# Small on-chip copies issued by SyncE, turned items at fixed places, first blocks of a chunk transposed later

## The chip, the cores and the metric

One core of one Trainium2 chip. Time is device microseconds of that core, from the start of the program to its end. Engines are TensorE (PE), VectorE (DVE), ScalarE (ACT), GpSimd (POOL) and SyncE (SP).

## What is computed

2048 samples, 32 embedding tables with 64 columns. For each of the 496 pairs of fields a 64 by 64 matrix joins the two embeddings; the 496 numbers and 16 dense features go through a small MLP.

```python
e = jnp.stack([tbl_0[ids[:, 0]], ..., tbl_31[ids[:, 31]]], axis=1)    # 2048 x 32 x 64
p, q = e[:, row], e[:, col]                                          # 496 pairs
z = jnp.einsum('bni,oni,bno->bn', p, kernel, q)
h = jnp.concatenate([z, dense_ctx], axis=1)                          # 512
h = jnp.maximum(h @ W_top1 + b_top1, 0.0)                            # 512
h = jnp.maximum(h @ W_top2 + b_top2, 0.0)                            # 256
y = h @ W_top3                                                       # 1
```

All of it in float32. The kernel splits each operand of a matmul into a rounded high part and a low rest and adds three products.

## The kernel before, in words

The batch is cut into 8 chunks of 256 samples. A chunk is 62 *items* (table `ITEMS`), each four pairs' worth of work or, for a *turned* item, sixteen (8 fields times two groups, for 128 samples). All engines run the same list, item by item, `g` counting through all chunks (`TOTAL` = 496).

**GpSimd** gathers rows of the tables, 64 indirect DMAs a chunk, in eight blocks of four fields ("fours"). Blocks 0 and 1 land in `nat`, which has two halves by the chunk's parity, the other six in a ring of four in `landing`.

**TensorE** for each item: `contract(g)` makes `t_ps` from the kernel steps and the fields, 12 matmuls of 256 columns, or 6 of 512 for a turned item. It writes one of three slots, so it waits until the product of item g-3 is made (L469, `T_SLOTS`). Where `units_at(g)` says so (about every four ordinary items) it sums the products of four ordinary items with a selector matrix into `z_ps` (`sum_unit`). Where `FOUR_AT` says so it transposes one block of four fields into `x_ps` (`transpose_four`). The table holds eight places in a chunk; the first three, which are negative, lie in the chunk before. `FIRST_ITEM[q]` is the first item that needs the split of block q, and `contract` waits there for `lo_made`. The sums of the last unit of a chunk stand at item 2 of the next, between `contract` of item 2 and the transposition of block 3, behind `add_nat`, which adds the turned items' results and waits until all twelve are summed.

**VectorE** multiplies `t_ps` by the other field of each pair, `multiply(g)`, 128 x 1024 an item, into one of eight `product` slots. Behind that it computes the low parts: `split_four` stands two items behind the place in `FOUR_AT` (in chunk 0, for blocks 0 to 4, at the place itself).

**ScalarE** copies `x_ps` to `xt` and rounds it to `x_hi` (`take_four`), copies `z_ps` to `z_stage` (`take_block`), and sums the product of each turned item, 32 instructions in two groups, three and four places behind the item (`sum_nat`, L602). It also issues `fill_xe`: six DMAs that copy fields from `xt` to `xe` in another arrangement, for the one item of every two blocks that pairs fields inside them (`("x1", p)`, `multiply` waits for `xe_made` there, L732). `xe` has one buffer. The places are in `XE_AT`.

The order of ScalarE within one `g` is: `take_four`, `fill_xe`, `take_block`, `sum_nat`.

**SyncE** loads the kernel in 16 parts (`load_k`, each from the fourth on waits for a split), stores `z_stage` (`finish_block(c, b)`, two a chunk, b = 1 after item 2 of the next chunk) and waits for the store to land. After the second of an odd chunk it issues sixteen DMAs of one row of dense features each (L382). In the last chunk it also loads the MLP's weights and `z`.

The turned items stand at 4, 6, 10, 13, 18, 21, 26, 31, 37, 43, 50 and 57. The item that reads `xe` is 2, 14, 33 and 54. `FIRST_ITEM` is 0, 0, 3, 7, 15, 23, 34, 46.

Of the kernel before, what the change touches and what calls it, by code (L numbers as in the profile page):

```python
# [11 lines left out]
P = 128  # L12
B, FIELDS, D = 2048, 32, 64
# [3 lines left out]
CHUNK = 256  # L17
CHUNKS = B // CHUNK
TILES = CHUNK // P
M = FIELDS // 2  # L20
FOURS = M // 2
# [15 lines left out]
NAT_FOURS = NAT_TWOS // 2  # L37
NAT_FIELDS = 2 * NAT_TWOS

NAT_PLACES = {2: (1, 3), 3: (3, 6), 4: (3, 6), 5: (3, 8), 6: (3, 9), 7: (4, 11)}  # L40
ITEMS = []
FIRST_ITEM = []
for q in range(FOURS):
    FIRST_ITEM.append(len(ITEMS))
    a, b, p = 2 * q, 2 * q + 1, q // 2
    if q in NAT_PLACES:
        rows = [(("row", b, k), ("row", b, k + 1)) for k in range(0, NAT_TWOS, 2)]
        rows += [(("row", a, k), ("row", b, k)) for k in range(NAT_TWOS, a)]
    else:
        rows = [(("row", a, k), ("row", b, k)) for k in range(a)]  # L50
    inner = [(("x1", p, None), ("x2", p, None))] if q % 2 else []
    at = len(rows) // 2 if q == FOURS - 1 else len(rows)
    items = [(("x3", p - 1, None), ("x3", p, None))] if q % 4 == 3 else []
    items += rows[:at] + inner + rows[at:]
    for t, place in enumerate(NAT_PLACES.get(q, ())):
        items.insert(place, ("nat", a, t))
    ITEMS += items
N_ITEMS = len(ITEMS)
TOTAL = CHUNKS * N_ITEMS
STANDARD = [j for j, item in enumerate(ITEMS) if item[0] != "nat"]  # L60
NAT = [j for j, item in enumerate(ITEMS) if item[0] == "nat"]
UNITS = len(STANDARD) // 2
# [4 lines left out]
def steps_of(j):  # L67
    if ITEMS[j][0] == "nat":
        return [("row", ITEMS[j][1], k) for k in range(NAT_TWOS)]
    return list(ITEMS[j])  # L70
# [4 lines left out]
for j, item in enumerate(ITEMS):  # L75
    if item[0] != "nat":
        K_ORDER += steps_of(j)
    elif item[2] == 0:
        at = len(K_ORDER) // 4 * 4
# [30 lines left out]
def inner_item(p):  # L110
    return ITEMS.index((("x1", p, None), ("x2", p, None)))
# [37 lines left out]
BATCHES = [range(u, min(u + 2, UNITS)) for u in range(0, UNITS, 2)]  # L149


FOUR_AT = (-14, -9, -4, 2, 10, 18, 26, 34)
FIRST_FOUR_AT = (-1, -1, 2, 6, 14, 18, 28, 40)


XE_AT = (-4, 8, 20, 42)
FIRST_XE_AT = (-1, 8, 20, 42)


K_FIRST = 5  # L160
K_BEHIND_FOUR = (10, 12, 14, 16)
K_AHEAD = 3
# [12 lines left out]
def placed(table, first_table, g):  # L175
    return [(c, q) for c in range(CHUNKS) for q in range(len(table))
            if g == c * N_ITEMS + table[q] and c or g == first_table[q] and not c]


def fours_at(g):  # L180
    return placed(FOUR_AT, FIRST_FOUR_AT, g)


def xe_at(g):
    return placed(XE_AT, FIRST_XE_AT, g)


def is_nat(g):
    return g >= 0 and ITEMS[g % N_ITEMS][0] == "nat"
# [54 lines left out]
def build(nc, ids, dense_t, tables, kern, w1, b1, w2, b2, w3, out):  # L244
# [3 lines left out]
    with ctx:  # L248
        def sem(name):
            return ctx.enter_context(nc.semaphore(name))  # L250

        def sb(name, shape, dt=F32, on=ctx):
            return on.enter_context(nc.sbuf_tensor(name, shape, dt))
# [18 lines left out]
        xt = sb("xt", [P, M, CHUNK], F32, pair_phase)  # L272
        xe = sb("xe", [P, XE, CHUNK], F32, pair_phase)
# [3 lines left out]
        nat = sb("nat", [P, 2, TILES, NAT_FIELDS, D], F32, pair_phase)  # L277
# [36 lines left out]
        hi_made = sem("hi_made")  # L314
        lo_made = sem("lo_made")
        xe_made = sem("xe_made")
        t_done = sem("t_done")
        products_done = sem("products_done")
# [45 lines left out]
        @block.sync  # L364
        def _(sp):
            def load_k(n):
                if n >= K_AHEAD:
                    sp.wait_ge(k_split_done, n - K_AHEAD + 1)
                sp.dma_start(k_part(k_raw, n),
                             kern[n, :, :min(8, NS - 8 * n), :]).then_inc(k_loaded[n], 16)  # L370

            def finish_block(c, b):
                w, part = divmod(c, 2)
                n = c * BLOCKS + b
                sp.wait_ge(z_copied, n + 1)
                sp.dma_start(z_dram[w, 2 * b:2 * b + 2, :, part * CHUNK:(part + 1) * CHUNK].rearrange("s p n -> p s n"),
                             z_stage[:]).then_inc(z_stored, 16)
                sp.wait_ge(z_stored, (n + 1) * 16)
                if part:
                    for n, (rows, row) in enumerate(DENSE_ROWS):  # L380
                        if rows // 2 == b:
                            sp.dma_start(z_dram[w, rows, row:row + 1, :], dense_t[n:n + 1, w * WIDE:(w + 1) * WIDE])\  # L382
                              .then_inc(dense_stored, 16)

            def load_z(w):
                sp.wait_ge(dense_stored, 16 * DENSE * (w + 1))
                sp.dma_start(z_raw[:, w], z_dram[w].rearrange("b p n -> p b n")).then_inc(z_loaded[w], 16)

            rows = ids.rearrange("(t p) f -> p t f", p=P)
            sp.dma_start(ids_sb[:, :TILES, :], rows[:, :TILES, :]).then_inc(ids_loaded[0], 16)  # L390
            for n in range(K_PARTS):
                load_k(n)
                if n == 3:
                    sp.dma_start(ids_sb[:, TILES:, :], rows[:, TILES:, :]).then_inc(ids_loaded[1], 16)
            sp.dma_start(b1_sb[:], b1.rearrange("(p m) -> p m", p=P)).then_inc(small_loaded, 16)
            sp.dma_start(b2_sb[:], b2.rearrange("(p m) -> p m", p=P)).then_inc(small_loaded, 16)
            sp.dma_start(w3_sb[:], w3.rearrange("(p m) -> p m", p=P)).then_inc(small_loaded, 16)
            for c in range(CHUNKS):
                for b in range(BLOCKS):
                    finish_block(c, b)  # L400
                    if c == CHUNKS - 1 and b == 0:
                        sp.wait_ge(t_done, c * N_ITEMS + mlp_items)
                        sp.dma_start(w1_raw[:], w1.rearrange("(k p) n -> p k n", p=P)).then_inc(w_loaded, 16)
                        sp.dma_start(w2_raw[:], w2.rearrange("(k p) n -> p k n", p=P)).then_inc(w_loaded, 16)
                        for w in range(WIDES - 1):
                            load_z(w)
            load_z(WIDES - 1)
            sp.wait_ge(y_made, 1)
            sp.dma_start(out.rearrange("(c n) o -> c (n o)", c=WIDES), y_sb[0:97:32, :]).then_inc(y_stored, 16)
            sp.wait_ge(y_stored, 16)  # L410
# [33 lines left out]
        def _(pe):  # L444
# [21 lines left out]
            def contract(g):  # L466
# [3 lines left out]
                if c == 0:  # L470
                    pe.wait_ge(k_split_done, max(K_PLACE[step] for step in steps_of(j)) // 8 + 1)
                if j in FIRST_ITEM:
                    pe.wait_ge(lo_made, c * FOURS + max(q for q in range(FOURS) if FIRST_ITEM[q] == j) + 1)
                halves = (slice(0, D), slice(D, P))
# [99 lines left out]
        def _(act):  # L574
# [28 lines left out]
                if group:  # L603
                    last.then_inc(nat_summed, 1)

            def fill_xe(c, p):
                a, b = 4 * p, 4 * p + 2
                act.wait_ge(hi_made, c * FOURS + 2 * p + 2)
                if c or p:

                    act.wait_ge(products_done, (c * N_ITEMS if p else (c - 1) * N_ITEMS) + inner_item((p - 1) % 4) + 1)
                low, high = slice(0, D), slice(D, P)
                act.dma_start(xe[low, 0, :], xt[high, b, :]).then_inc(xe_made, 16)
                act.dma_start(xe[low, 2, :], xt[low, b, :]).then_inc(xe_made, 16)
                act.dma_start(xe[high, 0::2, :], xt[high, b + 1:b + 2, :].broadcast_to([D, 2, CHUNK])).then_inc(xe_made, 16)  # L615
                act.dma_start(xe[low, 1::2, :], xt[low, a + 1:a + 2, :].broadcast_to([D, 2, CHUNK])).then_inc(xe_made, 16)  # L616
                act.dma_start(xe[high, 1, :], xt[low, a, :]).then_inc(xe_made, 16)  # L617
                act.dma_start(xe[high, 3, :], xt[high, a, :]).then_inc(xe_made, 16)  # L618

            def take_block(n):  # L620
                act.wait_ge(summed, last_unit(n) + 1)
                if n:
# [19 lines left out]
            for g in range(-1, TOTAL):  # L642
                for c, q in fours_at(g):
                    take_four(c, q)
                    while c == 0 and q < len(K_BEHIND_FOUR) and done < K_BEHIND_FOUR[q]:
                        round_k(done)
                        done += 1
                for c, p in xe_at(g):
                    fill_xe(c, p)
                if block_at(g) is not None:  # L650
                    take_block(block_at(g))
                for group in range(2):
                    if is_nat(g - 3 - group):
                        sum_nat(g - 3 - group, group)
                if g - (CHUNKS - 1) * N_ITEMS in PIECE_ITEMS:
                    round_piece(PIECE_ITEMS.index(g - (CHUNKS - 1) * N_ITEMS))
# [162 lines left out]
```

## Time and profile before

| | us |
|---|---|
| runs shown, median of 3 | 818.34 (814.87 to 820.5) |
| profiled execution | 826.06 |
| its span | 824.3 |
| TensorE busy | 729.7 (89%) |
| VectorE busy | 653.1 (79%) |
| ScalarE busy | 500.2 (61%) |
| GpSimd busy | 494.2 (60%) |

The mean granted clock of TensorE is 0.977 of full speed. A row of a timeline gives start, duration, engine, line, operation and tiles; in brackets stands how long the engine was idle before it and who ended that. Busy time of PE is modelled at the ends of matmuls. ACTq and SPq are the DMA issues on the queues of ScalarE and SyncE.

### The profile page before, as it was taken

Reading aid. Unit: us, or ns where it says so; the run is one execution under the profiler, and the core shown is the slowest. Engines: PE = TensorE matmul, PEld = TensorE weight load, DVE = VectorE, ACT = ScalarE, POOL = GpSimd, SP = SyncE. Lnnn points to the kernel's source line nnn. Section 1 sums busy time; section 2 is a strip of 40 time slices with the busy share of each in tenths; the row PEclk is TensorE's granted clock in tenths of the full one; section 3 lists DMA queues with packets and bytes.
Section 4 is the critical chain, followed back from the end, with each engine's and each line's share of the span. In section 5 each row is a group of like instructions: output and inputs, shape, how many; then the busy total and the mean of one; then the engine's idle time right before and its main releaser. Section 6 shows DMA issues by size and latency. Waiting matters only on the chain.

```text
span 824.3 us, 20763 instructions
## 1 busy us (share of the span) xinstructions
PE 729.7 (89%) x7600; PEld 489.2 (59%) x7600; DVE 653.1 (79%) x605; ACT 500.2 (61%) x3281; POOL 494.2 (60%) x518
## 2 busy tenths in 40 slices
PE   0277999989998998899989999899989999979998
PEld 0255666656656665656655666466656666556886
DVE  3576998989898896899798989789889988976321
ACT  4346845866577635875477558665686468654542
POOL 7777777777777777777677757774777550000000
PEclk9978999999999999999999999999999999989999
DMA  7721122222232222212222222221322221160100
GB/s 232 229 66 44 38 65 65 55 53 66 53 69 52 66 51 68 55 30 62 67 59 44 66 52 61 53 66 43 68 54 66 47 61 27 27 244 15 52 0 1
DMA packets 50334, 53.43 MB, mean 65 GB/s; under 512 B 16436, under 2 KB 37428, under 8 KB 50232
## 3 DMA queue, kind: packets, MB, share of 16 engines
q0 software_dynamic: 16384, 16.81, 9.6%
q10 hardware_dynamic: 19456, 16.79, 8.6%
q1 hardware_dynamic: 14392, 18.50, 6.9%
q8 instruction: 60, 0.98, 0.5%
q14 instruction: 42, 0.34, 0.1%
HBM read 31.07 MB, written 4.33 MB: 43 GB/s over the span
## 4 chain that ended last, share of the span: by engine, by line
PE 37%; ACT 28%; DVE 11%; issue 9%; ACTq 9%; POOL 3%; DMA 2%; DVEq 0%; SPq 0%
ACT product L602 24%; PE t_ps L491 12%; DVE product L736 10%; PE z_ps L505 10%; PE x_ps L461 3%; PE t_ps L481 3%; POOL nat L438 2%; ACTq L618 2%; ACT x_hi L590 2%; ACTq L617 2%; PE t_ps L540 2%; PE t_ps L542 2%; PE t_ps L541 2%; ACTq L616 2%; ACTq L615 1%
## 5 line engine op out<-in xcount | busy, mean ns | idle before, releaser
L736 DVE TENSOR_TENSOR product<-t_ps,xt 128x1024 f32<-128x1024 f32 x368 | 431.9, 1216 | 64.3 <-PE t_ps L491 63.2
L438 POOL DMA_INDIRECT landing<-tbl,ids_sb x384 | 367.7, 958 | 140.0 <-issue 113.7
L602 ACT ACTIVATE product<-product 128x64 f32<-128x64 f32 x1536 | 368.2, 244 | 97.0 <-DVE product L736 77.8
L491 PE MATMUL t_ps<-x_hi,k_hi 64*128 64x256 f32 x1600 | 255.9, 315 | 41.4 <-DVE product L736 21.8
L602 ACT ACTIVATION_READ_ACCUMULATOR product<-product 128x1 f32 x1536 | 291.7, 190 | 0.0
L491 PEld LDWEIGHTS t_ps<-x_hi,k_hi 64*128 64x128 f32 x1600 | 156.2, 190 | 136.2 <-DVE product L736 74.2
L491 PE MATMUL t_ps<-x_hi,k_lo 64*128 64x256 f32 x1600 | 230.9, 283 | 0.0
L491 PE MATMUL t_ps<-x_lo,k_hi 64*128 64x256 f32 x1600 | 230.7, 283 | 0.0
L505 PE MATMUL z_ps<-product,selector 128*32 128x512 f32 x1600 | 197.2, 609 | 0.3 <-DVE product L736 0.3
L491 PEld LDWEIGHTS t_ps<-x_hi,k_lo 64*128 64x128 f32 x1600 | 157.1, 191 | 1.1
L491 PEld LDWEIGHTS t_ps<-x_lo,k_hi 64*128 64x128 f32 x1600 | 157.1, 191 | 0.0
L438 POOL DMA_INDIRECT nat<-tbl,ids_sb x128 | 125.8, 983 | 40.1 <-issue 38.4
L585 ACT ACTIVATE xt<-x_ps 128x512 f32<-128x512 f32 x64 | 37.8, 590 | 140.9 <-PE x_ps L461 140.9
L736 DVE TENSOR_TENSOR product<-t_ps,nat 128x1024 f32<-128x1024 f32 x96 | 116.7, 1216 | 4.7 <-ACT product L602 3.8
L505 PEld LDWEIGHTS z_ps<-product,selector 128*32 128x32 f32 x1600 | 41.6, 110 | 81.6 <-issue 44.8
L702 DVE TENSOR_TENSOR x_lo<-xt,x_hi 128x512 fp32r<-128x512 f32 x64 | 43.9, 686 | 20.4 <-ACT x_hi L590 19.2
L481 PE MATMUL t_ps<-k_hi,x_hi 64*128 64x512 f32 x192 | 43.6, 449 | 3.0 <-DVE product L736 2.9
L736 DVE TENSOR_TENSOR product<-t_ps,xe 128x1024 f32<-128x1024 f32 x32 | 39.0, 1220 | 7.6 <-DMA xe<-xt 4.9
L481 PE MATMUL t_ps<-k_lo,x_hi 64*128 64x512 f32 x192 | 38.9, 401 | 0.0
L481 PE MATMUL t_ps<-k_hi,x_lo 64*128 64x512 f32 x192 | 38.3, 395 | 0.0
L461 PEld LDWEIGHTS x_ps<-identity,landing 128*128 128x128 f32 x192 | 21.0, 145 | 28.1 <-issue 20.5
L590 ACT ACTIVATE x_hi<-x_ps 128x512 fp32r<-128x512 f32 x64 | 37.6, 587 | 0.0
(45 smaller groups left out, 401.7 us busy)
## 6 DMA issues: line engine op xcount, KB each, us to landing
xe<-xt ACTq DMA_DIRECT2D x128, 64.0 KB
xe<-xt ACTq DMA_DIRECT2D x64, 128.0 KB
k_raw<-kern SPq DMA_DIRECT2D x15, 512.0 KB, 4.6
landing<-tbl,ids_sb POOLq DMA_INDIRECT x384
z_scratch<-z_stage SPq DMA_DIRECT2D x16, 256.0 KB
z_raw<-z_scratch SPq DMA_DIRECT2D x4, 1024.0 KB, 9.9
nat<-tbl,ids_sb POOLq DMA_INDIRECT x128, 2.4
z_scratch<-dense_t SPq DMA_DIRECT2D x64, 2.0 KB
```

Of the source, the lines that this page charges most:

```text
L438: pool.indirect_dma_start(out=to[:, t, a, :], out_offset=None, in_=tables[f][:, :], in_offset=bass.IndirectOffsetOnAxis(ap=ids_sb[:, c * T ...
L461: last = pe.transpose(x_ps[:, a, t * P:(t + 1) * P], x[:, t, 2 * a:2 * a + 2].rearrange("p a d -> p (a d)"), identity[:])
L481: last = pe.matmul(t_ps[:, g % T_SLOTS, group].rearrange("p s n -> p (s n)"), x[rows, (c * FOURS + m // 2) % X_SLOTS, m % 2, t * P:(t + 1) ...
L491: last = pe.matmul(t_ps[:, g % T_SLOTS, group, half, :], k[n // K_STEPS][rows, n % K_STEPS, :], x[rows, (c * FOURS + two // 2) % X_SLOTS, ...
L505: last = pe.matmul(z_ps[32 * i:32 * i + 32, :], selector[:, 30 - 2 * r:62 - 2 * r], product[:, g % PRODUCT_SLOTS, 2 * group:2 * group + 2, ...
L540: pe.matmul(bank, w1_hi[:, k, out_cols], z_hi[:, c % 2, k, :], start=(k == 0), stop=False)
L541: pe.matmul(bank, w1_hi[:, k, out_cols], z_lo[:, c, k, :], start=False, stop=False)
L585: act.activation(xt[:, 2 * q:2 * q + 2, :], x_ps[:], ACT.Copy)
L590: act.activation(x_hi[:, n % X_SLOTS], x_ps[:], ACT.Copy).then_inc(hi_made, 1)
L602: last = act.activation(place, place, ACT.Copy, accum_out=z_nat[:, t, block % 2, row:row + 1])
L702: dve.tensor_tensor(x_lo[:, n % X_SLOTS], xt[:, 2 * q:2 * q + 2, :], x_hi[:, n % X_SLOTS].bitcast(F32), op=ALU.subtract).then_inc(lo_made, 1)
L736: dve.tensor_tensor(out, t, x, op=ALU.mult).then_inc(products_done, 1)
```

## The change

Three parts. `fill_xe` moves from ScalarE to SyncE with its waits and its six DMAs as they are; `XE_AT` goes. SyncE issues copy 0 of chunk 0 among the loads of the kernel, copies 1 to 3 of a chunk at the head of the chunk's part of its program, and copy 0 of the next chunk between the two `finish_block`. The turned items are put at fixed places, 4, 8, 12, 17, 21, 26, 31, 36, 41, 45, 50 and 54, so a turned item may stand among the items of another block. With that the items that read `xe` are 2, 13, 32 and 55, and `FIRST_ITEM` is 0, 0, 3, 6, 14, 22, 33, 46. The first three blocks of a chunk are transposed at items 51, 55 and 58 of the chunk before (before: 48, 53, 58); in chunk 0 blocks 3 and 4 at items 5 and 13 (before: 6 and 14).

```diff
-NAT_PLACES = {2: (1, 3), 3: (3, 6), 4: (3, 6), 5: (3, 8), 6: (3, 9), 7: (4, 11)}
+NAT_AT = {2: (4, 8), 3: (12, 17), 4: (21, 26), 5: (31, 36), 6: (41, 45), 7: (50, 54)}
+standard = []
...
+ITEMS = [item for _, item in standard]
+for q, places in NAT_AT.items():
+    for t, place in enumerate(places):
+        ITEMS.insert(place, ("nat", 2 * q, t))
+
+FIRST_ITEM = [min([ITEMS.index(item) for r, item in standard if r >= q] + [place for r in NAT_AT if r >= q for place in NAT_AT[r]])
+              for q in range(FOURS)]
...
-FOUR_AT = (-14, -9, -4, 2, 10, 18, 26, 34)
-FIRST_FOUR_AT = (-1, -1, 2, 6, 14, 18, 28, 40)
-
-
-XE_AT = (-4, 8, 20, 42)
-FIRST_XE_AT = (-1, 8, 20, 42)
+FOUR_AT = (-11, -7, -4, 2, 10, 18, 26, 34)
+FIRST_FOUR_AT = (-1, -1, 2, 5, 13, 18, 28, 40)
...
+            def fill_xe(c, p):
+                a, b = 4 * p, 4 * p + 2
+                sp.wait_ge(hi_made, c * FOURS + 2 * p + 2)
+                if c or p:
+
+                    sp.wait_ge(products_done, (c * N_ITEMS if p else (c - 1) * N_ITEMS) + inner_item((p - 1) % 4) + 1)
+                low, high = slice(0, D), slice(D, P)
+                sp.dma_start(xe[low, 0, :], xt[high, b, :]).then_inc(xe_made, 16)
+                sp.dma_start(xe[low, 2, :], xt[low, b, :]).then_inc(xe_made, 16)
+                sp.dma_start(xe[high, 0::2, :], xt[high, b + 1:b + 2, :].broadcast_to([D, 2, CHUNK])).then_inc(xe_made, 16)
+                sp.dma_start(xe[low, 1::2, :], xt[low, a + 1:a + 2, :].broadcast_to([D, 2, CHUNK])).then_inc(xe_made, 16)
+                sp.dma_start(xe[high, 1, :], xt[low, a, :]).then_inc(xe_made, 16)
+                sp.dma_start(xe[high, 3, :], xt[high, a, :]).then_inc(xe_made, 16)
...
             for n in range(K_PARTS):
                 load_k(n)
+                if n == K_BEHIND_FOUR[0] + K_AHEAD - 1:
+                    fill_xe(0, 0)
...
             for c in range(CHUNKS):
+                for p in range(1, FOURS // 2):
+                    fill_xe(c, p)
                 for b in range(BLOCKS):
+                    if b and c + 1 < CHUNKS:
+                        fill_xe(c + 1, 0)
                     finish_block(c, b)
...
-            def fill_xe(c, p):
...
-                for c, p in xe_at(g):
-                    fill_xe(c, p)
```

## Rows read from the trace of the kernel before

**Rows 1.** Windows: stretch, length, busy us of PE, PEld, DVE, ACT, POOL, clock, DMA, GB/s

```profile
47.70:141.80 94.10, 84.18 (x916) 56.09 (x914) 78.29 (x74) 57.71 (x405) 71.47 (x75) 0.95 0.23 55
141.80:226.90 85.10, 80.47 (x914) 52.91 (x912) 76.22 (x71) 55.84 (x403) 64.68 (x68) 1.00 0.25 59
226.90:317.90 91.00, 83.83 (x914) 54.29 (x912) 76.15 (x70) 56.17 (x404) 68.99 (x73) 0.96 0.26 57
317.90:406.40 88.50, 82.33 (x914) 53.93 (x912) 76.23 (x71) 56.07 (x403) 63.88 (x68) 0.98 0.24 56
406.40:492.50 86.10, 80.66 (x914) 52.96 (x912) 76.14 (x70) 55.15 (x402) 60.98 (x64) 1.00 0.25 57
492.50:580.60 88.10, 82.67 (x914) 53.31 (x914) 76.08 (x70) 55.84 (x403) 60.77 (x65) 0.98 0.24 56
580.60:666.00 85.40, 80.61 (x914) 52.97 (x914) 76.25 (x70) 55.83 (x403) 60.63 (x65) 1.00 0.25 58
666.00:751.00 85.00, 75.49 (x833) 49.02 (x831) 75.53 (x69) 56.63 (x400) 6.91 (x8) 0.96 0.28 85
```

**Rows 2.** Chain of waits in order of time: start, us, what

```profile
123.60 2.35 PE t_ps L491 x36
126.81 1.85 PE z_ps L505 x16
```

**Rows 3.** Timelines of TensorE and VectorE where a chunk begins, and at 356

```profile
223.21 1.13 PE L515 MATMUL z_ps<-identity,z_nat 128*128 128x128 f32 x8 [1.29 <-ACT product L602]
...
226.88 1.22 DVE L736 TENSOR_TENSOR product<-t_ps,xt 128x1024 f32<-128x1024 f32 x1 [2.70 <-PE t_ps L491]
...
312.69 1.13 PE L515 MATMUL z_ps<-identity,z_nat 128*128 128x128 f32 x8 [2.90 <-ACT product L602]
...
317.90 1.23 DVE L736 TENSOR_TENSOR product<-t_ps,xt 128x1024 f32<-128x1024 f32 x1 [6.36 <-PE t_ps L491]
...
355.99 0.39 PE L491 MATMUL t_ps<-x_hi,k_hi 64*128 64x256 f32 x2 [1.60 <-DVE product L736]
```

**Rows 4.** Windows of two microseconds behind two waits

```profile
314.00:316.00 2.00, 2.00 (x11) 0.55 (x4) 0.00 (x0) 0.00 (x0) 1.39 (x3) 0.50 0.08 16
...
356.00:358.00 2.00, 1.85 (x24) 1.52 (x24) 2.00 (x2) 1.89 (x16) 1.70 (x2) 1.00 0.16 32
```

**Rows 5.** Timelines of ScalarE and VectorE: issues of copies and their readers

```profile
215.34 0.48 ACTq L613 DMA_DIRECT2D xe<-xt  x1
...
218.47 0.62 ACTq L618 DMA_DIRECT2D xe<-xt  x1
...
222.95 1.23 DVE L736 TENSOR_TENSOR product<-t_ps,xe 128x1024 f32<-128x1024 f32 x1 [0.41 <-DMA xe<-xt]
...
306.31 2.25 ACTq L618 DMA_DIRECT2D xe<-xt  x1
...
310.32 1.23 DVE L736 TENSOR_TENSOR product<-t_ps,xe 128x1024 f32<-128x1024 f32 x1
```

**Rows 6.** Timeline of SyncE behind chunk 1

```profile
227.61 0.36 SPq L376 DMA_DIRECT2D z_scratch<-z_stage  x1
229.76 10.86 SPq L382 DMA_DIRECT2D z_scratch<-dense_t  x16
```

**Rows 7.** Timelines of VectorE and TensorE at the split of block 5, chunk 3

```profile
342.02 0.68 DVE L702 TENSOR_TENSOR x_lo<-xt,x_hi 128x512 fp32r<-128x512 f32 x1
...
342.85 0.38 PE L491 MATMUL t_ps<-x_hi,k_hi 64*128 64x256 f32 x2 [0.84 <-DVE x_lo L702]
```

**Rows 8.** Timeline of TensorE in chunk 0

```profile
69.97 0.58 PE L491 MATMUL t_ps<-x_hi,k_hi 64*128 64x256 f32 x2 [4.15 <-DVE x_lo L702]
...
77.11 0.65 PE L461 MATMUL x_ps<-identity,landing 128*128 128x128 f32 x4
```

**Rows 9.** Timelines of GpSimd and TensorE: last gather of chunk 1, its block's transposition

```profile
168.00 0.94 POOL L438 DMA_INDIRECT landing<-tbl,ids_sb  x1 [0.30 <-issue]
...
183.35 0.66 PE L461 MATMUL x_ps<-identity,landing 128*128 128x128 f32 x4
```

More of the change, by code:

```diff
@@ L38 @@
 NAT_FIELDS = 2 * NAT_TWOS
-NAT_PLACES = {2: (1, 3), 3: (3, 6), 4: (3, 6), 5: (3, 8), 6: (3, 9), 7: (4, 11)}
-ITEMS = []
-FIRST_ITEM = []
+NAT_AT = {2: (4, 8), 3: (12, 17), 4: (21, 26), 5: (31, 36), 6: (41, 45), 7: (50, 54)}
+standard = []
 for q in range(FOURS):
-    FIRST_ITEM.append(len(ITEMS))
     a, b, p = 2 * q, 2 * q + 1, q // 2
-    if q in NAT_PLACES:
+    if q in NAT_AT:
         rows = [(("row", b, k), ("row", b, k + 1)) for k in range(0, NAT_TWOS, 2)]
@@ L52 @@
     at = len(rows) // 2 if q == FOURS - 1 else len(rows)
[L53 to L57, printed above, removed]
+    x3 = [(("x3", p - 1, None), ("x3", p, None))] if q % 4 == 3 else []
+    standard += [(q, item) for item in x3 + rows[:at] + inner + rows[at:]]
+ITEMS = [item for _, item in standard]
[4 more added lines that the diff above has]
+              for q in range(FOURS)]
 N_ITEMS = len(ITEMS)
@@ L181, in fours_at @@
     return placed(FOUR_AT, FIRST_FOUR_AT, g)
-def xe_at(g):
-    return placed(XE_AT, FIRST_XE_AT, g)
 def is_nat(g):
@@ L604, in sum_nat @@
                     last.then_inc(nat_summed, 1)
-            def fill_xe(c, p):
[L607 to L618, printed above, removed]
             def take_block(n):
```

## The prediction

> **What bounds the kernel now.** I began with the stretches of one chunk each, cut where VectorE starts the product of item 3 [rows 1]. Seven stretches span 47.7 to 666.0 us, the eighth runs to the last product. In the three at full clock TensorE is busy 80.47, 80.66 and 80.61 us of 85.1, 86.1 and 85.4; VectorE only 76. So a chunk costs 80.6 us of TensorE plus its waits, and nothing below that is to be had without less work on TensorE. Next the chain of waits gave TensorE's unit prices [rows 2]: three items in 2.35 us (0.8 each), four selector sums for four items in 1.85.
>
> Then I read the timelines where one chunk passes to the next [rows 3]. TensorE's queue there holds: item 2, `add_nat`, the last unit's sum, a transposition, item 3. `add_nat` waits for ScalarE's sums of the twelfth turned item: 1.29 us at 223.21, but 2.90 at 312.69. From the release to the product of item 3 it is 3.67 us (223.21 to 226.88) in the first case and 5.21 (312.69 to 317.90) in the second, where the granted clock fell to 0.50, the 1.2 GHz level [rows 4]. A wait of 1.60 at 355.99 left it at 1.00 (2.4 GHz). The 2.90 has a plain cause: the sixth copy's issue took ScalarE's queue 2.25 us at 306.31 [rows 5], and behind it the sums ran from 308.56 to about 312.6, 4 us for one turned item.
>
> **The change part by part.**
>
> *Issue of the copies.* The six DMAs of `fill_xe` occupy ScalarE's queue from 215.34 to 219.09, 3.75 us for 0.5 MB [rows 5], four times a chunk. Those 15 us leave ScalarE, which is busy 56 us of 85 and is no bound; they count only where TensorE waits for ScalarE. In a chunk at full clock that is the 1.3 us of `add_nat`. With the twelfth turned item at 54 instead of 57 and no copies ahead of it, its 4 us of sums are over by item 61 and this wait goes; so does the 1.60 wait, for VectorE's split then no longer waits behind ScalarE.
>
> SP takes the same six issues. What stands behind them there? Copies 2 and 3 of a chunk, and copy 0 of the next, find SP idle. Copy 1 does not: in program order it stands behind `finish_block(c, 1)` of the chunk before. Call T the start of product 3. After chunk 1 the store was issued at 227.61 (T+0.7), and from 229.76 on SP issued the sixteen dense rows for 10.86 us, up to 240.62, which is T+13.7 [rows 6]. This is so after chunks 1, 3 and 5; after even chunks there are no dense rows and SP is free at T+2.9. Issue takes 3.75. From the last issue's end to landing the trace bounds both ways: VectorE waited for the copy until 222.95, 3.86 after 219.09; at 310.32 it went without a wait, 1.76 after 308.56 [rows 5]. I take 2.5, nearer the case without a pile-up, for at T+17 only gathers move. So copy 1 is there at T+20.0 in chunks 2, 4, 6 and at T+9.2 in 1, 3, 5, 7.
>
> When is it wanted? Item 13 is its reader. TensorE needs ten items (8.0), two batches of sums (3.7), a transposition (0.65 [rows 8]) and the wait at item 6 worked out below (1.6): T+13.9. In odd chunks the copy is 4.7 us early. In even chunks it is 6.1 late. TensorE goes on with items 14 and 15 to T+15.5, then needs the slot that product 13 frees, at T+20.0+1.2=21.2. It idles 5.7 us, far more than the 2.90 that halved the clock, and the slow restart cost 5.21-3.67=1.5 there. That is 7.2 us a chunk, three times 21.6. Bounds: a landing of 1.76 or 3.86 makes the idle time 5.0 or 7.1, and the clock adds nothing or 1.5, so 5.0 to 8.6 each, 15 to 26 in all.
>
> The Trainium skill, page "DMA: Bandwidth & Descriptors", section "Anatomy of one DMA", puts set-up and completion of a DMA at about 2.0 us whatever its size, fitted on DMAs that GpSimd issues; by an estimate with 2.0 in place of 2.5 the three stalls would cost 1.5 us less in all. The section "Rules for kernel authors" of that page says that spreading DMAs over SP, ScalarE and GpSimd does not help bandwidth and only saves issue time; that speaks against this change, and only those 3.75 us a fill could then be won.
>
> *Places of the turned items.* Their work is the same. Every waiting neighbour moves though: the blocks of four fields are first needed at items 6, 14 and 22, not 7, 15 and 23, while `split_four` still stands behind the products of items 4, 12 and 20. Today the split of block 5 ends at 342.70 and TensorE starts item 23 at 342.85 after 0.84 us [rows 7]. One item (0.8) less of cover makes it about 1.5 at item 22. At item 6 nothing lies between: in rows 3 product 3 starts at T, product 4 at T+1.1, the split ends at T+2.9, TensorE has done item 5 by T+1.4, so it waits 1.6, where it waited for nothing. At item 14 the batch of sums behind item 12 (1.85) covers it. Sum: 3.1 us, against waits of 0.9 (split) and 1.6 (its consequence) now. Other short waits for a product (0.6 in all in that chunk) stay. Below zero these waits can't go; were they covered it is the rival below.
>
> *First blocks transposed later* (items 51, 55, 58 for 48, 53, 58). They are first needed at items 0, 0 and 3 of the next chunk; the second has its split behind item 57, five items (4 us) early. Costs nothing; if that cover went, 0.6 to 1.1 us per chunk.
>
> *Chunk by chunk.* After: 80.6+3.1+0.6=84.3, call it 84.2 for a chunk with its copy in time, 91.4 for one without. Against 85.1, 88.5, 88.1 (chunks 1, 3, 5) that saves 0.9, 4.3, 3.9; against 91.0, 86.1, 85.4 (2, 4, 6) it loses 0.4, 5.3 and 6.0. Chunk 7 saves 0.8.
>
> *Chunk 0.* Block 3 is transposed behind item 5 instead of behind item 6 and the sums; product 3 starts at 47.7 [rows 1], items 4 and 5 at the slow clock (1.4 each, by the 1.5 of clock on four pieces of work above) are done near 49.7, and transposition (1.0), ScalarE's two copies (1.1) and the split (0.8) put item 6 at 52.6. Eight items, two batches of sums (10.1), transposition, copies and split (2.5) put item 14 at 65.2; TensorE's 4.15 us wait at 69.97 for the split of block 4, behind a run of ScalarE's sums, shrinks to about 2 [rows 8]. Four more items, sums and item 18 put block 5's transposition at 71, now 77.11. As VectorE also has two kernel splits there I count 5.5, and 0.9 for the rest (1.29 of `add_nat` less the longer split wait). Chunk 0: 6.4.
>
> *Gathers.* POOL needs 1.25 us a gather, 64 a chunk, 80. The last of chunk 1 ends at 168.94 and block 7 is transposed at 183.35 [rows 9]: 14 us, 12 after landing. 7 or 8 of them are used up, so POOL is hidden by some 4 us. A chunk of 84 us keeps it so.
>
> Sum: 6.4+0.9-0.4+4.3-5.3+3.9-6.0+0.8=4.6 us. Profiled execution: 826.1 to 821.5. The runs shown have a median of 818.3, 0.9% lower, so I forecast 813.5 by the same difference. The kernel's measurement can tell about 1% from no change (under 810.2, over 826.5).
>
> **The rivals.**
>
> (a) *Forecast*, 813.5, own range 805 to 822: chance 0.53. Of it 0.14 lies under 810.2, 0.37 within, 0.02 above.
>
> (b) *The copy is not late*: the sixteen rows' issues come apart faster, or the copies land before item 13. For it: at the store's 0.36 us an issue [rows 6] the sixteen would be over by T+8.7 and the copy there by T+14.9, one microsecond late and within the three slots. Against: the sixteen did take 10.86 us, 0.68 each. 813.5-21.6=792. Chance 0.12.
>
> (c) *TensorE's waits for the splits are covered*, because VectorE runs closer behind than my walk has it. 3.1 a chunk, 8 chunks: 813.5-25=789. Chance 0.09. Against: rows 7 already show 0.84 with an item more of cover.
>
> (d) *Slower: the copies' issue is slow on SP.* The sixth copy's issue took 2.25 us once [rows 5]. At 2 us each a fill takes 12 instead of 3.75: three chunks lose 8.3 more, the four odd ones have it at T+17.4, 3.5 late, idle 3.1 and 1.5 of clock: 24.9+18.4, so 857. It ends over 826.5 from 0.75 us more per issue on. Chance 0.11.
>
> (e) *The new waits for splits drop the clock.* 1.60 did not, 2.90 did, and mine are 1.5 and 1.6. If one does in every chunk: 8 times 1.5, 825.5; both, 837.5. Chance 0.15 (0.06 and 0.09).
>
> POOL as the bound is left out, for the margin above.
>
> **How the numbers follow.** Faster than 810.2: 0.14+0.12+0.09=0.35. Within: 0.37+0.06=0.43. Slower: 0.02+0.11+0.09=0.22. The range 786 to 828 holds (a), (b), (c) and the first half of (e), 0.80. Both signs are in it: my own case alone is 805 to 822.
>
> **What would show it.** Right: product 13 of chunks 2, 4, 6 waits about 6 us for the copy DMA and the clock is 0.50 behind it; in chunks 1, 3, 5, 7 it doesn't; the copies follow the dense rows in SP's timeline; `add_nat` waits for nobody; item 6 starts after a wait of 1.6 for a split, item 22 after 1.5; odd stretches last 84, even ones 91; busy TensorE stays at 80.6. Wrong: a late copy in odd chunks (d), none (b), no split waits (c), clock under 0.98 in odd stretches (e), or POOL never waiting for TensorE.

## The result, and the profile after

| | before | after |
|---|---|---|
| median of the runs, us | 818.53 (4) | 843.15 (4) |
| profiled execution, its span | 826.06, 824.3 | 845.08, 843.3 |
| TensorE busy | 729.7 | 740.7 |
| VectorE busy | 653.1 | 654.5 |
| mean granted clock | 0.977 | 0.962 |

The changed kernel is slower: ratio 1.031, 95% interval 1.027 to 1.035. I had forecast 813.5 with 786 to 828 as the range; the time lies 15 us above it. Medians are of all runs of a kernel, while ratios leave out runs over 1.5% above its fastest, so the two can differ where the runs spread widely.

These are the windows of one chunk each, cut at product 3 as in [rows 1], of the changed kernel; the last one is the MLP behind the last product.

```profile
43.10:137.90 94.80, 84.81 (x917) 55.18 (x914) 78.41 (x74) 58.06 (x405) 72.04 (x75) 0.93 0.24 55
137.90:226.70 88.80, 83.54 (x914) 53.74 (x912) 76.36 (x71) 56.06 (x403) 67.31 (x71) 0.96 0.25 57
226.70:318.50 91.80, 83.70 (x915) 53.97 (x912) 76.37 (x71) 56.08 (x403) 69.56 (x74) 0.96 0.24 57
318.50:407.20 88.70, 83.47 (x914) 54.21 (x912) 76.33 (x70) 56.03 (x403) 60.96 (x65) 0.96 0.24 55
407.20:503.50 96.30, 86.47 (x914) 54.86 (x913) 76.36 (x70) 56.05 (x403) 60.90 (x65) 0.93 0.22 51
503.50:589.00 85.50, 80.28 (x914) 53.09 (x914) 76.37 (x70) 56.06 (x403) 61.20 (x65) 1.00 0.25 57
589.00:680.70 91.70, 81.73 (x914) 53.98 (x914) 76.35 (x70) 56.06 (x403) 61.18 (x65) 0.98 0.23 53
680.70:769.50 88.80, 77.83 (x832) 48.67 (x830) 75.67 (x69) 56.66 (x400) 7.66 (x9) 0.94 0.27 82
769.50:843.00 73.50, 69.55 (x320) 55.43 (x320) 19.54 (x22) 32.58 (x44) 0.00 (x0) 1.00 0.06 19
```

Chunks 1 to 7 take 88.8, 91.8, 88.7, 96.3, 85.5, 91.7 and 88.8 us, against 85.1, 91.0, 88.5, 86.1, 88.1, 85.4 and 85.0 in [rows 1]. The clock tells them apart: only chunk 5 has 1.00, and it is the one in which TensorE's busy time is the 80.3 us of the work. Product 3 of chunk 0 starts 4.6 us earlier (43.1 for 47.7), and the chunk is 0.7 longer. The sum, -4.6+0.7+3.7+0.8+0.2+10.2-2.6+6.3+3.8=18.5, is nearly all of the 19.0 us between the spans.

The places to look at in TensorE's timeline of the changed kernel are the starts of items 6 and 22 (start, duration, and in brackets the idle time before and what ended it):

```profile
140.97 0.39 PE L505 MATMUL t_ps<-x_hi,k_hi 64*128 64x256 f32 x2 [1.75 <-DVE x_lo L700]
...
164.74 0.38 PE L505 MATMUL t_ps<-x_hi,k_hi 64*128 64x256 f32 x2 [1.73 <-DVE x_lo L700]
...
506.63 0.38 PE L505 MATMUL t_ps<-x_hi,k_hi 64*128 64x256 f32 x2 [1.75 <-DVE x_lo L700]
```

In VectorE's timeline, the product behind each of the three:

```profile
146.41 1.22 DVE L734 TENSOR_TENSOR product<-t_ps,xt 128x1024 f32<-128x1024 f32 x1 [3.20 <-PE t_ps L505]
...
170.16 3.49 DVE L734 TENSOR_TENSOR product<-t_ps,xt 128x1024 f32<-128x1024 f32 x3 [3.19 <-PE t_ps L505]
...
510.42 1.23 DVE L734 TENSOR_TENSOR product<-t_ps,xt 128x1024 f32<-128x1024 f32 x1 [1.55 <-PE t_ps L505]
```

And the windows behind the first and the third of these waits:

```profile
142.00:145.00 3.00, 3.00 (x16) 0.46 (x13) 1.21 (x1) 2.20 (x19) 2.39 (x3) 0.52 0.59 153
508.00:511.00 3.00, 3.00 (x36) 1.73 (x30) 1.45 (x2) 1.85 (x16) 2.39 (x3) 1.00 0.78 170
```

The same wait of 1.75 us is followed by a clock of 0.52 (most of the window at 1.2 GHz) at 142 and of 1.00 (2.4 GHz) at 508. The selector sums behind the two waits, in TensorE's timeline, take 3.47 and 1.93 us:

```profile
141.88 3.47 PE L519 MATMUL z_ps<-product,selector 128*32 128x512 f32 x16
...
507.54 1.93 PE L519 MATMUL z_ps<-product,selector 128*32 128x512 f32 x16
```

Where the clock falls, VectorE's next stop is 3.20 us and not 1.55: 1.65 us for each fall. In chunks 1 to 7 the wait stands in 14 places, 1.73 to 1.75 us every time, and behind nine of them the clock fell (VectorE's stop is 3.14 to 3.24 us there, 1.54 or 1.55 in the other five).

The late copies are there too. In SyncE's timeline of chunk 4, the dense rows and then the first and the last of the six issues of the copy:

```profile
410.11 10.94 SPq L376 DMA_DIRECT2D z_scratch<-dense_t  x16
421.15 0.54 SPq L386 DMA_DIRECT2D xe<-xt  x1
...
424.33 1.93 SPq L391 DMA_DIRECT2D xe<-xt  x1
```

and in VectorE's the product that waits for them:

```profile
428.38 1.23 DVE L734 TENSOR_TENSOR product<-t_ps,xe 128x1024 f32<-128x1024 f32 x1 [5.18 <-DMA xe<-xt]
```

The other two waits for a copy are 3.42 (246.12) and 5.28 us (608.68). TensorE in its turn waits for the products behind them, 2.85, 4.62 and 4.72 us; this is the second:

```profile
429.66 0.58 PE L505 MATMUL t_ps<-x_hi,k_hi 64*128 64x256 f32 x2 [4.62 <-DVE product L734]
```

Behind each of the three the clock fell to 0.50. `add_nat` starts at 222.99 with no wait.

### The profile page after: what moved, and what is told of

It reads as the page before. It is cut to its first block, busy times and chain, and to the rows that moved or that the text cites. A ratio compares the mean times of both kernels' runs of the same rounds, so it can differ in the third digit from the quotient of the medians.

```text
span 843.3 us, 20752 instructions
## 1 busy us (share of the span) xinstructions
PE 740.7 (88%) x7600; PEld 491.1 (58%) x7600; DVE 654.5 (78%) x605; ACT 502.0 (60%) x3281; POOL 492.8 (58%) x518
## 4 chain that ended last, share of the span: by engine, by line
PE 64%; DVE 13%; issue 11%; POOL 4%; SPq 4%; DMA 3%; ACT 1%; DVEq 0%; ACTq 0%
PE t_ps L505 27%; PE z_ps L519 20%; DVE product L734 11%; PE t_ps L495 4%; PE x_ps L475 3%; SPq L376 2%; DVE x_lo L700 2%; POOL nat L452 2%; POOL landing L452 2%; PE t_ps L554 2%; PE t_ps L556 2%; PE t_ps L555 2%; PE z_ps L529 1%; DMA z_scratch<-z_stage 1%; DMA xe<-xt 1%
## 5 line engine op out<-in xcount | busy, mean ns | idle before, releaser
L734 DVE TENSOR_TENSOR product<-t_ps,xt 128x1024 f32<-128x1024 f32 x368 | 434.8, 1218 | 91.6 <-PE t_ps L505 87.7
L519 PE MATMUL z_ps<-product,selector 128*32 128x512 f32 x1600 | 210.5, 644 | 0.3 <-DVE product L734 0.3
L519 PEld LDWEIGHTS z_ps<-product,selector 128*32 128x32 f32 x1600 | 43.1, 113 | 83.0 <-issue 50.7
L734 DVE TENSOR_TENSOR product<-t_ps,xe 128x1024 f32<-128x1024 f32 x32 | 38.9, 1216 | 14.4 <-DMA xe<-xt 13.9
L475 PE MATMUL x_ps<-identity,nat 128*128 128x128 f32 x64 | 11.4, 304 | 28.4 <-DMA nat<-tbl,ids_sb 28.4
```

Of the source, the lines that this page charges most:

```text
L475: last = pe.transpose(x_ps[:, a, t * P:(t + 1) * P], x[:, t, 2 * a:2 * a + 2].rearrange("p a d -> p (a d)"), identity[:])
L519: last = pe.matmul(z_ps[32 * i:32 * i + 32, :], selector[:, 30 - 2 * r:62 - 2 * r], product[:, g % PRODUCT_SLOTS, 2 * group:2 * group + 2, ...
L734: dve.tensor_tensor(out, t, x, op=ALU.mult).then_inc(products_done, 1)
```

## The experiments

Theory S: what makes the kernel slower are TensorE's two new waits for a split in each chunk, and the slow clock behind them. Theory C: the copies behind SyncE's dense rows do. Ratios are to the kernel before on the same chip, with 95% intervals.

**First part alone.** The kernel before with the copies on SyncE, the diff of `fill_xe` above and nothing else.

> The kernel before with the first part of the change alone: the six copy DMAs of fill_xe issued by SyncE, places of the turned items and of the transpositions as before. Theory S (the loss is TensorE's new waits of 1.75 us for a split ahead of items 6 and 22, and the slow clock behind them): those waits don't arise here, so this is within 1% of before, 810 to 825: three late copies cost some 15, and the wait ahead of add_nat and ScalarE's lateness give 10 to 15 back. Theory C (the loss is the copies behind SyncE's sixteen dense rows): the whole loss is here, 838 to 848.

Measured 808.1 us, ratio 0.986 (0.984 to 0.989). It contains the late copies, all three (TensorE's waits for product 14 are 6.93, 6.93 and 5.82 us; the split waits are 0.84 each), and still is the faster kernel. Theory C falls: the loss isn't here, but the late copies are. The time is 2 us under the lower end that S gave, so S had their price or the gain from ScalarE a little wrong too.

**First part taken back.** The changed kernel with the copies on ScalarE, at their old places.

```diff
-                for p in range(1, FOURS // 2):
-                    fill_xe(c, p)
...
+                for c, p in xe_at(g):
+                    fill_xe(c, p)
```

> The changed kernel with fill_xe given back to ScalarE at its old places (XE_AT -4, 8, 20, 42); turned items and transpositions as changed. Theory S: the waits for splits ahead of items 6 and 22 are still there in every chunk, only the three late copies go: 826 to 834, still slower than before by 1 to 2%. Theory C: the loss is gone, 815 to 820.

Measured 824.1 us (813.5 to 829.8), with a ratio of the comparison at 0.999 (0.994 to 1.005). The median lies just under the 826 to 834 of S; by the ratio it would be 819, inside the 815 to 820 of C. It doesn't tell the theories apart. The waits for splits are all there, and in its profile (829.8) the clock fell behind eight of the fourteen.

**Copy 1 ahead of the dense rows**, in the changed kernel.

```diff
-                for p in range(1, FOURS // 2):
+                for p in range(2 if c and c % 2 == 0 else 1, FOURS // 2):
                     fill_xe(c, p)
...
                 if part:
+                    if b and c + 1 < CHUNKS:
+                        fill_xe(c + 1, 1)
                     for n, (rows, row) in enumerate(DENSE_ROWS):
```

> The changed kernel, but after chunks 1, 3 and 5 SyncE issues copy 1 of the next chunk before the sixteen dense rows and not behind them. Both theories: product 13 no longer waits for a copy. Theory S: chunks 2, 4 and 6 become as long as the others, 4.6 us of idle TensorE and up to 1.5 of clock each, 12 to 18 in all: 825 to 831. Theory C: 818 to 822.

Measured 823.1 us (812.4 to 829.5), ratio 0.996 (0.993 to 0.999). No product waits for a copy any more. Ten runs of one program spread over 17 us; its profile (824.6) has the 1.75 us waits in the same 14 places, with the clock falling behind six of them. The spread goes with the clock: the four runs of 812.4 to 817.9 have a mean granted clock of 0.981 to 0.987, the five of 824.6 to 829.5 one of 0.973 to 0.977. A spread that comes with the falls is what S says. The median lies between the two expectations and the ratio, which would give 816, below both.

**Sums ahead of items 6 and 22**, in the changed kernel: the same matmuls, two batches of each chunk one place earlier. In the kernel before, one of these batches stood ahead of item 7, the first that needed block 3, and covered its split; the change moved the first use to item 6, so that the batch came to stand behind it.

```diff
-            if g == items_of_unit(c * UNITS + batch[-1])[-1] + 3 for u in batch]
+            if g == items_of_unit(c * UNITS + batch[-1])[-1] + 3 - (items_of_unit(batch[-1])[-1] + 3 in (6, 22)) for u in batch]
```

> The changed kernel, but the two batches of selector sums that stood behind item 6 and behind item 22 stand ahead of them (places 5 and 21); the work is the same. Theory S: the 1.93 us of sums fill the 1.75 us waits for the split, and the clock has no cause to fall there: 8 chunks x 3.5 us of waits and some 10 slow stretches of 1.6 us, so 795 to 805. Theory C: 840 to 846.

Measured 812.7 us, ratio 0.992 (0.989 to 0.995), 30 us less than the changed kernel. C expected no gain. It is 8 us over S's upper end: with the waits gone TensorE reaches item 13 sooner, and the copies, which are no earlier, cost more, 21.4 us of VectorE's waiting for 13.9.

**The split one product earlier, and one later.**

```diff
-    return 0 if c == 0 and q < 5 else 2
+    return 0 if c == 0 and q < 5 else 1 if q in (3, 5) else 2
...
-                for c, q in [f for d in (0, 2) for f in fours_at(g - d) if lo_behind(*f) == d]:
+                for c, q in [f for d in (0, 1, 2, 3) for f in fours_at(g - d) if lo_behind(*f) == d]:
```

For the split one product later the 1 ahead of `if q in (3, 5)` is a 3.

> The changed kernel, but VectorE's splits of blocks 3 and 5 stand one product earlier in its order (behind items 3 and 19). Theory S: TensorE's 1.75 us waits ahead of items 6 and 22 shrink by one product, 1.13, in 14 places (16 us), and what is left, 0.6, is too short for the clock to fall (about ten stretches of 1.6): 815 to 828. Without any part of the clock in it: 827. Theory C: 843.

Measured 820.7 us, ratio 0.999 (0.996 to 1.002).

> The changed kernel, but VectorE's splits of blocks 3 and 5 stand one product later (behind items 5 and 21). Theory S: each of 14 waits grows from 1.75 to about 2.9, 16 us, and the clock now falls behind every one, where now it falls behind ten of fourteen (6 us): 860 to 868. Theory C: 843 to 846, VectorE has time to spare.

Measured 867.1 us, ratio 1.053 (1.047 to 1.059). With the changed kernel's 843 between them the three make a series in which one number differs. TensorE's total wait for splits from 130 to 700 us, from the tables of waits of the kernel with the earlier split, the changed one and the one with the later split:

```profile
PE t_ps L505 <- DVE x_lo L700: 11.0, 21, 0.6
```

```profile
PE t_ps L505 <- DVE x_lo L700: 24.7, 19, 1.7
```

```profile
PE t_ps L505 <- DVE x_lo L700: 36.6, 18, 2.9
```

(total us, times, longest; the shorter waits at item 14 are in them). The waits ahead of items 6 and 22 are 0.60, 1.75 and 2.88 us. Behind none of those of 0.60 did the clock fall, behind nine of fourteen of 1.75, and behind twelve of fourteen of 2.88. Seven of these twelve times it had fallen already at the item that ended the wait. TensorE's timeline at one of them, in the kernel with the later split, and the window there:

```profile
145.31 0.58 PE L505 MATMUL t_ps<-x_hi,k_hi 64*128 64x256 f32 x2 [2.88 <-DVE x_lo L700]
```

```profile
145.00:147.00 2.00, 1.69 (x16) 1.49 (x20) 0.17 (x1) 2.00 (x19) 1.68 (x2) 0.50 0.43 103
```

So 1.15 us less wait, 14 times, is 16 us; it brought 22.5. 1.13 more cost 24. (By the ratios, which compare on one chip, it is 26 and 18.) Nine falls of 1.65 are another 15 us that the earlier split saves, and the late copies take part of it back: VectorE waits 20.2 us for them there, 13.9 in the changed kernel, 8.3 with the later split.

**Both orders mended** in the changed kernel: copy 1 ahead of the dense rows, and the sums ahead of items 6 and 22.

> The changed kernel with two orders mended: copy 1 of a chunk ahead of the sixteen dense rows on SyncE, and the two batches of sums ahead of items 6 and 22. Theory S with the late copies as the second term: both gains add up, 812.7 less the 20 that the first mend gave alone: 790 to 798.

Measured 787.7 us, ratio 0.960 (0.957 to 0.963), 2 us below what was expected. The mean granted clock of its profiled execution is 0.998. So the two costs together are 55 us of the changed kernel's 843, and the change without them is 33 us faster than the kernel before on the same chip (820.8).

**The first part with copy 1 ahead of the rows.** The kernel before, with the diff of `fill_xe` and that of copy 1 ahead of the dense rows.

> The kernel before with the copies on SyncE and copy 1 of a chunk ahead of the sixteen dense rows; turned items and transpositions as before. If the three late copies cost what they cost in the changed kernel (20 us in all), this is 808.1 less 20: 786 to 792, faster than both kernels. If the copies alone give nothing beyond the late ones, 805 to 810.

Measured 783.7 us, ratio 0.956 (0.953 to 0.959), 2 us below the expectation. Its chunks 1 to 3, in VectorE's timeline (product 3 of chunks 1, 2 and 3):

```profile
133.74 1.22 DVE L742 TENSOR_TENSOR product<-t_ps,xt 128x1024 f32<-128x1024 f32 x1 [1.88 <-PE t_ps L513]
...
215.65 1.22 DVE L742 TENSOR_TENSOR product<-t_ps,xt 128x1024 f32<-128x1024 f32 x1 [1.87 <-PE t_ps L513]
...
297.57 1.22 DVE L742 TENSOR_TENSOR product<-t_ps,xt 128x1024 f32<-128x1024 f32 x1 [1.88 <-PE t_ps L513]
```

81.9 us a chunk, every chunk alike, in which TensorE is busy 80.3. Against the first run of this section (808.1) the order on SyncE alone is worth 24.4 us.

**The third part alone**, on that kernel, for chunks 1 to 7; in chunk 0 blocks 3 and 4 stay at items 6 and 14.

> The faster kernel of the second group (before, copies on SyncE, copy 1 ahead of the dense rows; 783.7 us) with the third part of the change alone: the first three blocks of a chunk transposed at items 51, 55, 58 and not 48, 53, 58. Theory S: these splits have four items and more of cover, so nothing: 782 to 786, and all that separates it from the changed kernel with copy 1 ahead of the rows (823) is the places of the turned items. If the later transpositions have a part in the loss, 790 to 820.

Measured 786.7 us, ratio 0.960 (0.958 to 0.963). The interval touches that of the kernel without it, on another chip; a cost of up to 3 us can't be told from none. What separates 784 from the 823 of the changed kernel with copy 1 ahead of the rows is then, but for these 3 us and two places in chunk 0 that no run tried alone, the places of the turned items. By the run with both orders mended (787.7), all but some 4 us of it is the uncovered waits and the clock behind them.

**Last waits covered.** In the kernel of 783.7 us, the batch of sums behind item 23 ahead of it; then also the rounding of the MLP's operands later, `PIECE_ITEMS = (50, 52, 55, 57, 59)`.

> The same faster kernel (783.7 us) with the batch of sums that stands behind item 23 put ahead of it, so that it covers the last wait for a split, 0.84 us in each of 8 chunks. Theory S, TensorE the bound and its idle time the loss: 6.7 us less, 776 to 779. If VectorE is the bound once the long waits are gone: 782 to 785.

> The kernel of the run before this one, and in the last chunk the rounding of the MLP's weights and z two to three places later (items 50, 52, 55, 57, 59 for 47, 50, 53, 56, 59), where TensorE waited 3.40 us behind a split that waited for the weights' DMA. 3 us less than that run: 773 to 776.

Measured 777.9 us, ratio 0.949 (0.947 to 0.952), and 775.2 us, ratio 0.946 (0.943 to 0.948). VectorE is no bound yet: 0.84 us of waiting in eight chunks were worth 5.8. The last one's chunks take 81.2 us, in which TensorE is busy 80.4. It is 5.4% faster than the kernel before and 8% faster than the changed one.

## Why the prediction was wrong

**What held.** TensorE is the bound: its 80.6 us a chunk came back as 80.3 at full clock, and the best kernel runs at 81.2. The copy that stands behind the dense rows is late in chunks 2, 4 and 6 and in no other. It was there at T+19.4, T+21.2 and T+19.6 against my T+20.0; the middle one is the one whose last issue took 1.93 us. The waits for a split came where I had put them. `add_nat` no longer waits.

**The step that failed** is the price of the clock behind these waits. My sum had nothing for it, and rival (e), "1.60 did not, 2.90 did, and mine are 1.5 and 1.6", gave it a chance of 0.15. It rested on the row at 355.99 in [rows 3] and the window behind it in [rows 4]. The same wait of the same item stands in every chunk from 1 to 7 of the kernel before, 1.58 to 1.71 us in six of them (2.09 in the seventh, with the clock falling behind it), and I had looked at one. In the trace of before, one chunk earlier, these are TensorE's wait, the window behind it, and the product on VectorE, a fence each:

```profile
264.85 0.39 PE L491 MATMUL t_ps<-x_hi,k_hi 64*128 64x256 f32 x2 [1.60 <-DVE product L736]
```

```profile
266.00:268.00 2.00, 2.00 (x16) 1.38 (x20) 2.00 (x2) 0.76 (x7) 1.39 (x3) 0.55 0.08 18
```

```profile
271.35 1.22 DVE L736 TENSOR_TENSOR product<-t_ps,xt 128x1024 f32<-128x1024 f32 x1 [2.02 <-PE t_ps L491]
```

There the clock fell. It did so too behind a wait of 1.83 us at a chunk's start, where the eight selector sums took 1.52 us and not 1.06:

```profile
401.19 1.13 PE L515 MATMUL z_ps<-identity,z_nat 128*128 128x128 f32 x8 [1.83 <-DVE product L736]
402.25 1.52 PE L505 MATMUL z_ps<-product,selector 128*32 128x512 f32 x8
```

With these rows the reading would have been "behind 1.6 us it sometimes falls". They would still not have given the size: one in six of such waits, at 1.5 us each, is an estimate of 3.5 us for fourteen waits, and the changed kernel had nine falls at 1.65, 15 us. My sign for it, a clock under 0.98 in odd stretches, came in chunks 1, 3 and 7 (0.96, 0.96, 0.94). Why the clock falls behind one wait of 1.75 us and not behind the next, no run here shows.

**Terms that were mis-sized.** The two waits are 1.75 and 1.73, not 1.6 and 1.5. At item 14, which I had covered by a batch of sums, TensorE waits 0.35 to 0.39, and 0.77 for a product later in each chunk, which I had not foreseen. Chunk 5, whose clock never fell and whose copy was in time, took 85.5 us for my 84.2: 1.3 us a chunk, 9 in seven. The late copies I had at 7.2 us each, 21.6 in all, with TensorE idle for 5.7. It was idle for 2.85, 4.62 and 4.72, as the other waits had made it late itself, and beside those waits and falls chunks 2, 4 and 6 leave some 18 us for the copies. Where the other waits are gone the copies cost more than I had, 24.4 us on the kernel before and 25.0 in the changed one (812.7 less 787.7).

Chunk 0: I had product 3 of chunk 1 at 135.4, it came at 137.87. That is 2.5 us late, but only because product 3 of chunk 0 had come 4.6 us early. From there the chunk took 94.8 us for my 87.7. TensorE's first transposition of a block out of `landing` waits for its gather's DMA, and the row that ends this wait differs between the kernels, here of before and after, a fence each:

```profile
42.20 1.12 PE L461 MATMUL x_ps<-identity,landing 128*128 128x128 f32 x4 [5.14 <-DMA landing<-tbl,ids_sb]
```

```profile
38.05 0.66 PE L475 MATMUL x_ps<-identity,landing 128*128 128x128 f32 x4 [1.43 <-DMA landing<-tbl,ids_sb]
...
48.09 1.12 PE L475 MATMUL x_ps<-identity,landing 128*128 128x128 f32 x4 [3.17 <-DMA landing<-tbl,ids_sb]
```

The next block's gather then held TensorE until 48.09, at a place where my walk through chunk 0 had no wait. What sets the landing of the first one is not shown; with the copies on SyncE it came at 41.42 in one kernel and at 38.74 in another.

For the profiled execution this adds up: 15 for the falls, 9 for the waits, 2.5 for chunk 0, less 3 for the copies, is 23 of the 23.6 us between 845.1 and my 821.5. The other 6 us to the forecast are its last step. I took 0.9% (8 us) off because the runs of before lay that far under its profiled execution; the changed kernel's median lies 1.9 under its own.

**What taking the copies off ScalarE was worth.** I named the 1.3 us of `add_nat` and a wait of 1.6 in a chunk, but it also took away the falls of the clock behind such waits and behind 2.90 and 1.83 us at 312.69 and 401.19; the sum had this without saying so, as it built each chunk up from 80.6 us at full clock. Without the two costs the kernel is at 788, where my sum without them was 767 (813.5 less 21.6 and 25), so the gain was overrated; the costs, 46.6 in my sum, are 55, so they were underrated.

**The rule on issue.** That issuing from another engine only saves issue time (the Trainium skill, "DMA: Bandwidth & Descriptors", "Rules for kernel authors") was no argument against the change: 3.75 us a fill off ScalarE were worth 37 us of 821 in the kernel with copy 1 ahead of the rows, since TensorE had waited behind ScalarE. From the last issue's end to the product the copies took 1.6, 2.1 and 2.0 us, and not my 2.5. That is near the 2.0 us that the section "Anatomy of one DMA" of that page of the Trainium skill gives as the fixed part, there for DMAs that GpSimd issues.

## What to carry to other kernels

Where one engine is the bound at a few per cent of slack, look in its queue for each new wait and for work that can be put ahead of it: two batches of sums a chunk, one place earlier, were worth 30 us. When DMA issues move to another queue, the question is what that queue issues just ahead of them at the worst moment; sixteen small rows cost 24 us until they were put behind. And before a rule about a wait's side effect is read off one row, look at every place in which the same wait occurs.

## What the runs showed of the hardware

In chunks 1 to 7 of these traces TensorE idle for 0.60 to 1.3 us never lowered the granted clock. Idle for 1.5 to 1.8 us it did in some places and not in others of the same program: behind 9 of 14 waits of 1.75 us in the changed kernel, 6 of 14 with copy 1 ahead of the rows, 8 of 14 with the copies back on ScalarE. The clock went from 1.00 to about 0.5 in the windows behind, and sixteen selector sums took 3.0 to 3.6 us for 1.93. At 2.88 us it fell behind 12 of 14. A program with many waits of 1.75 us spread over 812 to 830 us in ten runs, and the same work without them over 787 to 789 in six; the changed kernel itself, with as many such waits, stayed within 842 to 845 in four.
